# Both halves of an attention output in one PSUM bank, a fourth bank for scores, and the last loads issued early

## Chip, cores, metric

One Trainium2 chip, one of its cores. The metric is the device time of one execution in microseconds (us). The kernel before was timed three times: median 650.51 us (648.52 to 652.36).

## What is computed

A macaron block on x of shape (4, 1024, 128): half a mixture layer, attention, half a mixture layer, each on the layer norm of its input and added to it. The reference, cut:

```python
x = x + 0.5 * ffn(layernorm(x))       # gate = x @ gate_w.T + gate_b; top 2 of 8 experts per token
x = x + attn(layernorm(x))            # counts[e] over ALL tokens; out = sum_e counts[e] * relu(x @ W_e + b_e) / total
x = x + 0.5 * ffn(layernorm(x))
# attn: 16 heads of 8; latents of 64, up-projections, rotation of half of q and k,
# scores = q @ k.T / sqrt(8), causal softmax, y = att @ v, y @ Wc
```

The mixture weights every expert by how many of all 4096 tokens chose it, so no expert product of the second mixture can start before the gates of the last token are known.

## The kernel before

Five instruction streams are written out by hand, one per engine, and meet in semaphores; each engine works strictly in its order. The first mixture (f = 0), the attention's front (projections, rotation, splitting into bf16 parts) and the attention follow each other, then the second mixture (f = 2).

Attention runs over 16 groups n: 4 batches of 4 groups of 4 heads. A group has 36 slots s, 9 kinds of key and query pieces times 4 heads. At slot s TensorE issues the scores (L1212, 512 columns, into one of three banks `st_ps`), one unit of the maxima of a later group (L1194 masks, L1198 products, into one of three banks `work`, ten units ahead: `AHEAD`), and at even slots a part of the values (L1230): four fp32 matmuls, one per head, each of 32 weight columns that hold 8 value columns, a column of ones for the denominators and zeros. `LAG` is 8 slots: the values of the last kinds of group n are issued at slots 4 and 6 of group n + 1, and its own first at slot 8. VectorE reduces each maxima unit (L981). ScalarE turns scores into probabilities (L768), copies the turned maxima (L752) and, at slots 3 and 7 (`Y_COPY_SLOTS`), copies the two banks `y_ps` of the group before (queries 0 to 511 in bank 0, 512 to 1023 in bank 1) into `y_sb` (L759). GpSimd masks the diagonal tiles (L633) and stages the values (`v_st`, three buffers).

SP issues every DMA, in order. In a group: twelve loads of stacks for group n + 2 (L407, after a wait for the end of group n - 1), `store_y(n - 1)` with four DMAs that spread the denominators over 128 partitions (L431) and four that store the outputs (L435), a load of maxima, the store of the reciprocals (L441, after VectorE's `invert`), the second load of maxima.

In the last group there are no maxima. `load_outputs` (L457, L459) brings the outputs of one batch, all heads by 512 queries, and the reciprocals spread over rows, into one pair of buffers `y_t`, `rec_t` that all four batches share. VectorE divides (`divide_outputs`, L996), TensorE multiplies by Wc (`output_products`, L1241, at `OUTPUT_SLOTS`, two halves p a batch), VectorE adds to x (L1003) and takes statistics (L802 to L812), one batch after another. After it GpSimd's power (L516) gives the inverse deviations, VectorE normalizes (L819), and `ffn_front` turns chunks of 512 tokens: transposes (L1061), ScalarE's copies (L669, L672), gate products (L1068), their copy (L678) and their transposes (L1075). Batches 0 and 1 go first, then the last batch's output products, then batches 2 and 3. `add_gate_biases` and `expert_weights` pick the best two of all 32 tiles in 13 small VectorE operations (L832 to L867) and count (L868); the experts follow (L1118).

## Time and profile before

| | |
|---|---|
| time of the three runs, us | 652.36, 648.52, 650.51 |
| the profiled execution's own time, us | 648.27 |
| its span, first to last instruction, us | 646.5 |
| TensorE matmuls busy | 594.3 us (92%) |
| VectorE busy | 538.6 us (83%) |
| ScalarE busy | 394.5 us (61%) |
| GpSimd busy | 190.3 us (29%) |
| DMA | 34.40 MB, 53 GB/s |
| mean granted TensorE clock | 0.948 of full speed |
| chain that ended last | TensorE 77%, SP's queue 7%, VectorE 6%, DMA 4% |

Busy shares are means over stages. The span splits into the first mixture and the attention's front (0 to about 164 us), groups 0 to 14 (to 511), the last group (to about 544), the passage to the experts (to 583) and the experts of the second mixture. Matmuls are pipelined, so TensorE's busy time also holds short waits. Times in the rows are us from the span's start; "x4" is a count of instructions, and what stands in brackets is idle time before them and what ended it.

### The profile page before, as it was taken

What the parts mean: (1) busy time and instruction counts of PE and PEld (TensorE: products, weight loads), DVE (VectorE), ACT (ScalarE), POOL (GpSimd) and SP (SyncE); (2) the same over time, 40 slices, a digit from 0 to 9 for tenths busy, and PEclk for the clock granted to TensorE, in tenths of its full rate; (3) what the DMA queues carried; (4) which work ended last, traced back from release to release, by engine and by line L of the source; (5) the groups of instructions that cost most, each with busy time, mean ns of one, the idle gap of its engine ahead of it and who ended that gap; (6) DMA issues with size and microseconds to landing.
All of it is one profiled execution on the core that took longest, in us unless ns stands there. A gap on an engine that the chain in (4) does not pass through costs nothing.

```text
span 646.5 us, 14100 instructions
## 1 busy us (share of the span) xinstructions
PE 594.3 (92%) x5320; PEld 273.5 (42%) x5320; DVE 538.6 (83%) x1137; ACT 394.5 (61%) x783; POOL 190.3 (29%) x310
## 2 busy tenths in 40 slices
PE   1989998979999999999999999999999988559995
PEld 0445444633444444444444444444444343324442
DVE  6667987799899999999999999999999446545775
ACT  1700136830588888988988888898898946230000
POOL 4203585960122222222222222222222214100121
PEclk9979999985699999999999999999999988978999
DMA  9200000548201211211111121121110231200111
GB/s 281 57 1 1 1 1 0 124 119 224 75 25 39 60 37 29 60 46 25 54 53 37 37 60 41 26 60 46 27 52 12 69 110 39 70 0 16 34 32 49
DMA packets 28741, 34.40 MB, mean 53 GB/s; under 512 B 9985, under 2 KB 19969, under 8 KB 28673
## 3 DMA queue, kind: packets, MB, share of 16 engines
q1 hardware_dynamic: 28672, 33.50, 18.9%
q8 instruction: 42, 0.69, 0.4%
q14 instruction: 27, 0.21, 0.1%
HBM read 22.11 MB, written 10.75 MB: 51 GB/s over the span
## 4 chain that ended last, share of the span: by engine, by line
PE 77%; SPq 7%; DVE 6%; DMA 4%; ACT 2%; issue 2%; POOL 1%; POOLq 0%; DVEq 0%; ACTq 0%
PE banks L1230 24%; PE banks L1212 18%; PE banks L1118 18%; PE banks L1198 9%; SPq L398 3%; SPq L407 2%; PE banks L1194 2%; PE banks L1068 2%; PE banks L1061 1%; DMA acc<-rec_dram 1%; PE banks L1241 1%; PE banks L1181 1%; DVE pmax L981 1%; DVE stats L802 1%; DMA den<-y_sb 1%
## 5 line engine op out<-in xcount | busy, mean ns | idle before, releaser
L981 DVE TENSOR_REDUCE pmax<-banks 128x1 f32<-128x512 f32 (+2 forms) x576 | 350.0, 680 | 12.1 <-PE banks L1198 11.9
L768 ACT ACTIVATE prob<-banks 128x512 f32<-128x512 f32 x576 | 312.1, 606 | 57.8 <-PE banks L1212 51.0
L1198 PE MATMUL banks<-stack_k,stack_q 48*128 48x128 bf16 (+2 forms) x1280 | 195.4, 272 | 1.4 <-DVE pmax L981 1.4
L1212 PE MATMUL banks<-stack_q,stack_k 50*128 50x512 bf16 (+3 forms) x768 | 190.4, 332 | 0.9 <-DMA stack_q<-m_parts 0.7
L1230 PE MATMUL banks<-prob,v_st 128*32 128x256 f32 (+2 forms) x2304 | 184.9, 393 | 0.5 <-POOL prob L633 0.5
L633 POOL TENSOR_SCALAR_AFFINE_SELECT prob<-prob 128x512 f32<-128x512 f32 x128 | 80.2, 645 | 212.3 <-ACT prob L768 212.2
L1118 PE MATMUL banks<-ews,xnt_all 128*128 128x512 f32 x256 | 113.9, 607 | 2.8 <-DVE ews L878 2.8
L1212 PEld LDWEIGHTS banks<-stack_q,stack_k 50*128 50x128 bf16 x768 | 56.7, 94 | 131.2 <-ACT prob L768 109.2
L1198 PEld LDWEIGHTS banks<-stack_k,stack_q 48*128 48x128 bf16 x1280 | 87.5, 96 | 22.2 <-DVE pmax L981 13.0
L1118 PEld LDWEIGHTS banks<-ews,xnt_all 128*128 128x128 f32 x256 | 49.7, 195 | 64.7 <-issue 63.3
L921 DVE SCALAR_TENSOR_TENSOR x_sb<-banks,x_sb 128x512 f32<-128x512 f32 x64 | 43.8, 684 | 32.2 <-PE banks L1118 32.2
L1230 PEld LDWEIGHTS banks<-prob,v_st 128*32 128x32 f32 x2304 | 45.7, 108 | 53.1 <-issue 39.3
L557 POOL TENSOR_TENSOR x_sb<-x_sb,acc 128x512 f32<-128x512 f32 x16 | 20.3, 1266 | 118.1 <-DVE acc L921 118.0
L1194 PE MATMUL banks<-mask_k,mask_q 64*128 64x256 bf16 x256 | 51.7, 285 | 1.8 <-DMA stack_k<-parts_dram 1.7
L921 DVE SCALAR_TENSOR_TENSOR acc<-banks,acc 128x512 f32<-128x512 f32 x48 | 32.7, 681 | 0.0
L620 POOL CAST m_split<-neg_max 128x16 bf16<-128x16 f32 x32 | 6.3, 198 | 89.2 <-DVE neg_max L988 89.2
L1061 PE MATMUL banks<-ident,xn 128*128 128x128 f32 x72 | 14.8, 350 | 18.8 <-DVE xn L819 18.8
L1147 PE MATMUL banks<-xnt,w_qk 128*128 128x512 f32 x48 | 22.3, 601 | 2.5 <-DVE prob L962 2.2
L692 ACT ACTIVATE y_sb<-x_sb,shift,rstd 128x128 f32<-128x128 f32 x24 | 9.9, 483 | 22.8 <-POOL shift L568 22.8
L669 ACT COPY xnt<-banks 128x512 f32<-128x512 f32 x24 | 13.9, 585 | 15.8 <-PE banks L1061 15.8
L601 POOL TENSOR_TENSOR parts<-prob,parts 128x512 bf16<-128x512 f32 x16 | 21.3, 1352 | 0.9 <-ACT parts L716 0.6
L516 POOL TENSOR_TENSOR rstd<-var_eps,neg_half 128x8 f32<-128x8 f32 x8 | 13.9, 1755 | 25.6 <-DVE var_eps L810 25.6
(102 smaller groups left out, 393.4 us busy)
## 6 DMA issues: line engine op xcount, KB each, us to landing
stack_q<-parts_dram SPq DMA_DIRECT2D x32, 96.0 KB
stack_k<-parts_dram SPq DMA_DIRECT2D x32, 96.0 KB
parts_dram<-parts SPq DMA_DIRECT2D x3, 768.0 KB, 5.9
parts_dram<-parts SPq DMA_DIRECT2D x9, 256.0 KB, 6.3
x_sb<-x SPq DMA_DIRECT2D x4, 512.0 KB, 6.1
stack_q<-parts_dram SPq DMA_DIRECT2D x32, 64.0 KB
stack_k<-parts_dram SPq DMA_DIRECT2D x32, 64.0 KB
y_dram<-y_sb SPq DMA_DIRECT2D x64, 32.0 KB
```

What stands on the lines that cost most here:

```text
L601: nc.gpsimd.tensor_tensor(whole[:, 2, s, chunk_cols[p]], rest[p][s], whole[:, 1, s, chunk_cols[p]], ALU.subtract).then_inc(lo_ready, 1)
L633: ins = nc.gpsimd.affine_select(out=tiles, in_=tiles, compare_op=ALU.is_ge, fill=0.0, base=0, pattern=[[0, HG], [1, P]], channel_multiplie ...
L768: nc.scalar.activation(prob[:, s % N_PBUF, :], st_ps[index % N_RING][:], ACT.Exp, scale=SCALE).then_inc(exp_done, 1)
L921: nc.vector.scalar_tensor_tensor(out=total, in0=products, scalar=0.0, in1=total, op0=ALU.max, op1=ALU.add).then_inc(exp_used[f][s], 1)
L981: ins = nc.vector.tensor_reduce(pmax[:, j, qt:pieces[-1][0] + 1:step, c:c + 1], work[w][:].rearrange("p (a t) -> p a t", t=tiles * P), AX. ...
L1061: ins = nc.tensor.transpose(dst[:, t * P:(t + 1) * P], src[:, t, :], ident[:])
L1118: ins = nc.tensor.matmul(bank[4 * s + t][:], xnt_all[:, token:token + P], ews[:, 4 * s:4 * s + 4, :].rearrange("p e c -> p (e c)"), start= ...
L1147: nc.tensor.matmul(qk_ps[i], w_qk[:, i, :, :, :, :, :].rearrange("p s g h d j -> p (s g h d j)"), xnt[p][:], start=True, stop=True).then_i ...
L1194: nc.tensor.matmul(work[w][:].rearrange("p (a s t) -> p s a t", s=2, t=HALF_ROWS)[:, part, :, :], mask_q[own, part, :], mask_k[own, part, ...
L1198: ins = nc.tensor.matmul(work[w][:, col:col + tiles * P], stack_q[r][rows, j // 2, qt * P:(qt + 1) * P], stack_k[r][rows, j // 2, k0 * P:( ...
L1212: ins = nc.tensor.matmul(st_ps[index % N_RING][:, col:col + w], stack_k[r][rows, j // 2, kt * P:(kt + 1) * P], stack_q[r][rows, j // 2, q: ...
L1230: ins = nc.tensor.matmul(y_ps[q // CH][j * HROW:(j + 1) * HROW, q % CH:q % CH + w], v_st[r][:, kt, j, :], prob[:, (HG * b + j) % N_PBUF, c ...
```

## The change

- The outputs of both halves of the queries go into one bank, `y_ps = bank[0]`, 512 columns: within each head's 32 rows the first half takes rows 0 to 8, the second rows 16 to 24. The weights of the values are a 32-column window of 48 columns (`VPAD`) with the values in the middle; its place picks the rows, and the other rows get zeros added. One `start` clears the bank.
- ScalarE copies this bank once a group, at slot 6, after all values of the group. TensorE's first values of the next group wait for that copy (`y_copied`).
- Scores have four banks (`N_ST`). `v_st` has two buffers. `y_sb` is half as large.
- SP spreads the denominators with one DMA and stores the outputs with one (all 128 rows, so 256 KB where four stores of 32 KB stood).
- `load_outputs` has buffers of its own for each batch (`xnt_all`, `acc`, `ews`, `xnt`), and those of batches 0 to 2 are issued in SP's groups 11 to 13. VectorE divides all three batches ahead of the sums; the slots of the output products are 5, 9, 13, 17, 21, 25.
- After the last group the front takes batches 0 to 2 before the last batch's output products, and batch 3 after them. `best_two` runs for the first 24 tiles, and then for the last 8, whose gates lie in another bank. The normalized rows ahead of attention lie in `xnt_all`.

```diff
@@ -59,7 +59,12 @@
...
+N_ST = 4
...
+HALF_ROW = HROW // 2
+VPAD = HROW + HALF_ROW
...
-Y_COPY_SLOTS = (3, LAG - 1)
+Y_COPY_SLOT = LAG - 2
...
-OUTPUT_SLOTS = ((9, 11), (20, 22), (31, 33))
+OUTPUT_SLOTS = ((5, 9), (13, 17), (21, 25))
...
-        y_ps = bank[0:2]
-        st_ps = bank[2:5]
+        y_ps = bank[0]
+        out_ps = bank[0:2]
+        st_ps = bank[1:5]
...
+        counts_ps = bank[2]
...
+        gate_ps = {0: [bank[4]] * B, 2: [bank[4]] * (B - 1) + [bank[3]]}
...
-        v_st = [sb(f"v_st{r}", [P, KT, HG, HROW]) for r in range(N_RING)]
+        v_st = [sb(f"v_st{r}", [P, KT, HG, VPAD]) for r in range(2)]
...
-        y_sb = [sb(f"y_sb{r}", [P, T]) for r in range(N_RING)]
-        xn_second = xn + [y_sb[i // 2][:, i % 2 * CH:(i % 2 + 1) * CH].rearrange("p (t c) -> p t c", c=C)
-                          for i in range(2 * PAIRS - 2)]
...
+        y_sb = [sb(f"y_sb{r}", [P, CH]) for r in range(N_RING)]
...
+        xn_second = [xnt_all[:, n * CH:(n + 1) * CH].rearrange("p (t c) -> p t c", c=C) for n in range(2 * PAIRS)]
...
+        y_t = [[xnt_all[:, b * T + p * CH:b * T + (p + 1) * CH] for p in range(2)] for b in range(B)]
+        ews_flat = ews[:].rearrange("p e c -> p (e c)")
+        rec_t = [[acc[p][:] for p in range(2)], [ews_flat[:, p * CH:(p + 1) * CH] for p in range(2)],
+                 [xnt[p][:] for p in range(2)], [acc[p][:] for p in range(2)]]
...
+        y_dram = nc.dram_tensor("y_dram", [N_GROUP, P, CH], F32, kind="Internal").ap()
@@ -423,17 +431,13 @@
...
             def store_y(n, r):
-                sp.wait_ge(y_copied, 2 * n + 2)
+                sp.wait_ge(y_copied, n + 1)
                 apart(sp, sp_passed)
                 atleast(sp, rec_ready, n)
-                for j in range(HG):
-                    sp.dma_start(den[j * HROW:(j + 1) * HROW, :],
-                                 y_sb[r][j * HROW + DH:j * HROW + DH + 1, :].rearrange(
-                                     "a (k e) -> a k e", e=DEN_W)).then_inc(den_loaded, 16)
-                for j in range(HG):
-                    sp.dma_start(y_dram[ds(n, 1), j, :, :].rearrange("a r t -> (a r) t"),
-                                 y_sb[r][j * HROW:j * HROW + DH, :]).then_inc(y_written[r], 16)
+                sp.dma_start(den[:], y_sb[r][DH:P:HALF_ROW, :].rearrange("a (k e) -> a k e", e=DEN_W)).then_inc(
+                    den_loaded, 16)
+                sp.dma_start(y_dram[n], y_sb[r][:]).then_inc(y_written[r], 16)
@@ -441,31 +445,25 @@
...
+            y_rows = y_dram.rearrange("(b g) (j h r) t -> b (g j) h r t", b=B, h=2, r=HALF_ROW)
...
                 for p in range(2):
-                    reached(sp, attn_ready[p], it)
-                    sp.dma_start(y_t[p], y_rows[it, :, p * CH:(p + 1) * CH]).then_inc(y_loaded[p], 16)
-                    reached(sp, y_norm[p], it)
-                    sp.dma_start(rec_t[p][:], rec_rows[it:it + 1, :, p * CH:(p + 1) * CH].rearrange(
-                        "a h t -> h a t").broadcast_to([H, DH, CH])).then_inc(y_loaded[p], 16)
+                    sp.dma_start(y_t[it][p], y_rows[it, :, p, 0:DH, :]).then_inc(y_loaded[it][p], 16)
+                    sp.dma_start(rec_t[it][p], rec_rows[it:it + 1, :, p * CH:(p + 1) * CH].rearrange(
+                        "a h t -> h a t").broadcast_to([H, DH, CH])).then_inc(y_loaded[it][p], 16)
...
-                if last == 0:
-                    outputs_written((B - 1) * G)
-                    reached(sp, y_written[free_r], 16 * HG * len(range(free_r, N_GROUP, N_RING)))
-                    load_outputs(0)
...
-                if last == 0:
-                    for it in range(1, B - 1):
-                        load_outputs(it)
+                if 1 < last < B + 1:
+                    outputs_written(n)
+                    load_outputs(B - last)
...
             outputs_written(N_GROUP)
+            sp.wait_ge(attn_added[1], 2)
             load_outputs(B - 1)
...
                 split_last(n, n % 2)
-            def stage_values(n, r):
-                atleast(pool, pv_done, N_BATCH * (n - 2))
-                nc.gpsimd.tensor_copy(v_st[r][:, :, :, 0:DH], v_all[:, ds(n, 1), :, :].rearrange(
+            def stage_values(n):
+                atleast(pool, pv_done, N_BATCH * (n - 1))
+                nc.gpsimd.tensor_copy(v_st[n % 2][:, :, :, HALF_ROW:HALF_ROW + DH], v_all[:, ds(n, 1), :, :].rearrange(
@@ -749,14 +749,13 @@
...
-            def copy_outputs(n, r, turn, h):
-                act.wait_ge(pv_done, N_BATCH * n + (N_BATCH - 2 if h == 0 else N_BATCH))
-                if h == 0:
-                    reached(act, y_written[r], 16 * HG * turn)
-                nc.scalar.copy(y_sb[r][:, h * CH:(h + 1) * CH], y_ps[h][:]).then_inc(y_copied, 1)
+                nc.scalar.copy(m_parts[h][:], st_ps[index % N_ST][0:4 * KT, 0:P]).then_inc(m_copied, 1)
+            def copy_outputs(n):
+                act.wait_ge(pv_done, N_BATCH * (n + 1))
+                reached(act, y_written[n % N_RING], 16 * (n // N_RING))
+                nc.scalar.copy(y_sb[n % N_RING][:], y_ps[:]).then_inc(y_copied, 1)
...
-                    for h in range(2):
-                        if s == Y_COPY_SLOTS[h] and not first:
-                            copy_outputs(n - 1, (r - 1) % N_RING, turn - (r == 0), h)
+                    if s == Y_COPY_SLOT and not first:
+                        copy_outputs(n - 1)
...
-            for h in range(2):
-                copy_outputs(N_GROUP - 1, (N_GROUP - 1) % N_RING, (N_GROUP - 1) // N_RING, h)
-            front(2, 0, B - 2)
-            front(2, B - 2, B)
+            copy_outputs(N_GROUP - 1)
+            front(2, 0, B - 1)
+            front(2, B - 1, B)
@@ -826,22 +823,35 @@
...
+            def best_two(f, tiles):
+                add_gate_biases(f, tiles)
+                one_hot_of_best(gates[:, tiles, :], first[:, tiles, :], tiles)
+                link(nc.vector.scalar_tensor_tensor(out=gate_tmp[:, tiles, :], in0=first[:, tiles, :], scalar=-BIG,
+                                                    in1=gates[:, tiles, :], op0=ALU.mult, op1=ALU.add))
+                one_hot_of_best(gate_tmp[:, tiles, :], second[:, tiles, :], tiles)
+                link(nc.vector.tensor_tensor(first[:, tiles, :], first[:, tiles, :], second[:, tiles, :], ALU.add))
@@ -992,8 +997,8 @@
             def divide_outputs(it):
                 for p in range(2):
-                    reached(v, y_loaded[p], 32 * (it + 1))
-                    nc.vector.tensor_tensor(y_t[p], y_t[p], rec_t[p][:], ALU.mult).then_inc(y_norm[p], 1)
+                    v.wait_ge(y_loaded[it][p], 32)
+                    nc.vector.tensor_tensor(y_t[it][p], y_t[it][p], rec_t[it][p], ALU.mult).then_inc(y_norm[p], 1)
@@ -1018,12 +1023,13 @@
                 if last:
                     for it in range(B - 1):
                         divide_outputs(it)
+                    for it in range(B - 1):
+                        add_outputs(it, work)
                         if it == 0:
                             invert(n - 1)
-                        add_outputs(it, work)
             def invert(n):
-                v.wait_ge(den_loaded, 16 * HG * (n + 1))
+                v.wait_ge(den_loaded, 16 * (n + 1))
                 atleast(v, rec_written, 16 * n)
                 nc.vector.reciprocal(rec[:], den[:]).then_inc(rec_ready, 1)
@@ -1035,16 +1041,18 @@
             v.wait_ge(means_ready[2], B - 1)
-            for it in range(B):
-                if it == B - 2:
-                    divide_outputs(B - 1)
-                    add_outputs(B - 1, y_ps)
-                    v.wait_ge(means_ready[2], B)
+            for it in range(B - 1):
                 for p in range(2):
                     normalize(2, it, p)
                 if it == 0:
                     invert(N_GROUP - 1)
-            add_gate_biases(2)
+            divide_outputs(B - 1)
+            add_outputs(B - 1, out_ps)
+            v.wait_ge(means_ready[2], B)
+            for p in range(2):
+                normalize(2, B - 1, p)
+            best_two(2, slice(0, (B - 1) * KT))
+            best_two(2, slice((B - 1) * KT, N_TILE))
             expert_weights(2)
             experts(2)
@@ -1223,13 +1231,14 @@
...
                 if b == 0:
                     pe.wait_ge(v_st_ready, n + 1)
-                if b < 2:
-                    atleast(pe, y_copied, 2 * n - 1 + b)
+                    atleast(pe, y_copied, n)
                 kt, q, w, col = PARTS[b][i]
+                place = HALF_ROW * (1 - q // CH)
                 for j in range(HG):
-                    ins = nc.tensor.matmul(y_ps[q // CH][j * HROW:(j + 1) * HROW, q % CH:q % CH + w],
-                                           v_st[r][:, kt, j, :], prob[:, (HG * b + j) % N_PBUF, col:col + w],
-                                           start=(kt == 0 and i == 0), stop=False, skip_group_check=True)
+                    ins = nc.tensor.matmul(y_ps[j * HROW:(j + 1) * HROW, q % CH:q % CH + w],
+                                           v_st[n % 2][:, kt, j, place:place + HROW],
+                                           prob[:, (HG * b + j) % N_PBUF, col:col + w],
+                                           start=(b == 0 and i == 0), stop=False, skip_group_check=True)
@@ -1282,10 +1291,10 @@
...
-            ffn_front(2, 0, B - 2)
+            ffn_front(2, 0, B - 1)
             for p in range(2):
-                output_products(B - 1, p, y_ps)
-            ffn_front(2, B - 2, B)
+                output_products(B - 1, p, out_ps)
+            ffn_front(2, B - 1, B)
             experts(2)
```

## Rows read from the trace of the kernel before

**Rows 1.** Stretches (length; busy PE, PEld, DVE, ACT, POOL; PEclk; DMA): steady, last group:

```profile
257.29:280.35 23.06, 22.99 (x294) 10.38 (x298) 22.39 (x40) 20.36 (x41) 6.11 (x13) 1.00 0.16 43
...
526.00:540.00 14.00, 12.48 (x105) 6.90 (x105) 8.12 (x27) 6.81 (x13) 2.51 (x3) 0.88 0.34 113
```

**Rows 2.** Timeline of VectorE in that group (start, us, instructions, idle before):

```profile
258.66 5.47 DVE L981 TENSOR_REDUCE pmax<-banks 128x4 f32<-128x512 f32 x9 [0.25 <-PE banks L1198]
...
270.17 5.47 DVE L981 TENSOR_REDUCE pmax<-banks 128x4 f32<-128x512 f32 x9 [0.35 <-PE banks L1198]
```

**Rows 3.** Timeline of ScalarE in the same group, slots 4 to 12:

```profile
261.37 0.58 ACT L759 COPY y_sb<-banks 128x512 f32<-128x512 f32 x1
...
261.83 2.08 ACT L768 ACTIVATE prob<-banks 128x512 f32<-128x512 f32 x4
...
264.22 2.26 ACT L768 ACTIVATE prob<-banks 128x512 f32<-128x512 f32 x4
```

**Rows 4.** Timeline of TensorE in the same group: slots 6, 8, 8 and 12:

```profile
262.12 0.64 PE L1230 MATMUL banks<-prob,v_st 128*32 128x256 f32 x8
...
263.00 0.33 PE L1212 MATMUL banks<-stack_q,stack_k 50*128 50x384 bf16 x1
...
263.55 0.64 PE L1230 MATMUL banks<-prob,v_st 128*32 128x256 f32 x8
...
265.95 0.39 PE L1212 MATMUL banks<-stack_q,stack_k 50*128 50x512 bf16 x1
```

**Rows 5.** Timeline of TensorE in the last group:

```profile
510.94 0.39 PE L1212 MATMUL banks<-stack_q,stack_k 50*128 50x512 bf16 x2
...
527.52 1.21 PE L1241 MATMUL banks<-wc_sb,y_sb 128*128 128x128 f32 x8 [2.94 <-DVE y_sb L996]
...
530.21 1.96 PE L1241 MATMUL banks<-wc_sb,y_sb 128*128 128x128 f32 x8
...
541.19 0.39 PE L1212 MATMUL banks<-stack_q,stack_k 50*128 50x512 bf16 x1
...
543.07 1.07 PE L1230 MATMUL banks<-prob,v_st 128*32 128x256 f32 x16 [0.49 <-POOL prob L633]
```

**Rows 6.** Chain that ended last (start, us, what), last group to experts:

```profile
532.74 0.32 PE banks L1212 x2
...
533.06 0.57 PE banks L1230 x8
...
552.56 4.95 DMA acc<-rec_dram
...
580.60 0.62 DVE counts L868
...
582.94 1.19 PE banks L1118
```

**Rows 7.** Waits of SP's queue: us in total, times, longest:

```profile
SPq L407 <- PE banks L1212: 45.1, 13, 3.5
```

**Rows 8.** Timeline of TensorE after the last group:

```profile
555.30 0.41 PE L1075 MATMUL banks<-ident,prob 8*128 8x8 f32 x4 [0.33 <-ACT prob L678]
...
558.27 1.16 PE L1241 MATMUL banks<-wc_sb,y_sb 128*128 128x128 f32 x8 [0.24 <-DVE y_sb L996]
...
564.18 2.14 PE L1061 MATMUL banks<-ident,xn 128*128 128x128 f32 x8 [4.75 <-DVE xn L819]
...
574.14 0.41 PE L1075 MATMUL banks<-ident,prob 8*128 8x8 f32 x4 [0.33 <-ACT prob L678]
```

**Rows 9.** Timeline of ScalarE in the first front after the last group:

```profile
550.54 0.59 ACT L669 COPY xnt<-banks 128x512 f32<-128x512 f32 x1 [0.46 <-PE banks L1061]
...
552.42 0.59 ACT L669 COPY xnt<-banks 128x512 f32<-128x512 f32 x1 [0.26 <-PE banks L1061]
```

**Rows 10.** Timeline of GpSimd: the last power operation:

```profile
562.98 1.70 POOL L516 TENSOR_TENSOR rstd<-var_eps,neg_half 128x8 f32<-128x8 f32 x1 [15.15 <-DVE var_eps L810]
```

**Rows 11.** Timeline of VectorE: the last reduction of maxima:

```profile
506.28 0.22 DVE L988 TENSOR_REDUCE neg_max<-pmax 128x16 f32<-128x64 f32 x1
```

More of the change, by code:

```diff
@@ L341, in build @@
         m_loaded = sem("m_loaded")
-        y_loaded = sem2("y_loaded")
+        y_loaded = [[sem(f"y_loaded{b}_{p}") for p in range(2)] for b in range(B)]
         y_norm = sem2("y_norm")
@@ L348, in build @@
         start_at_one = []
-        for pair in (v_ready, v_used, y_loaded, y_norm, y_written, attn_ready, attn_added):
+        for pair in (v_ready, v_used, y_norm, y_written, attn_ready, attn_added):
             start_at_one += pair
@@ L1100, in experts @@
                 pe.wait_ge(cnt_ready[f], 1)
[L1101 removed]
+                nc.tensor.matmul(counts_ps[:, 0:E], ones[:], counts[:], start=True, stop=True).then_inc(cnt_sum[f], 1)
                 for p in range(2):
```

80 lines of the change are left out of this document (36 added, 44 removed).

## The prediction

> **What bounds the kernel now.** I read the page for the stages first, then the busy time of one steady group, then each engine's order of work in that group, and last the chain that ended last from the last group to the experts. The attention runs 16 groups, and from the second to the fourteenth each takes the same 23.06 us (one of eleven windows that agree within 0.01) [rows 1]. In it VectorE is busy 22.39 us, ScalarE 20.36 us, and TensorE shows 22.99 us, which is not all streaming, since short waits hide between overlapping matmuls. VectorE, which reduces 36 units a group for the maxima of the group ahead, stands still twice, 0.25 and 0.35 us, both times for TensorE's maxima products [rows 2]. So VectorE and TensorE bound the period together and ScalarE has 2.7 us to spare.
>
> Two short holds of TensorE by ScalarE are seen in a group. At slot 8 the scores start at 263.00, 0.06 us after an exponential ends: the row of four from 261.83 steps by (2.08 - 0.60) / 3 = 0.49, so its second ends at about 262.94 [rows 3, 4]. At slot 12 they start at 265.95, just after the third exponential of the row from 264.22 [rows 3, 4]. Each costs at most 0.1 us. The ring of three score banks is therefore not what bounds the steady group.
>
> The last group is different. It has no maxima left and its first scores issue at 510.95, yet its values end at V = 543.07 + 1.07 = 544.14 [rows 5]: 33.2 us. TensorE stands behind an output product that waits 2.94 us for VectorE's division, which had waited for a load, and the clock has fallen when it goes on (granted 0.88 from 526 to 540 against 1.00 in the steady group [rows 1]): a product that takes 1.16 us elsewhere takes 1.96 [rows 5, 8]. From V to the experts at 582.94 it is another 38.8 us [rows 6], almost all of it one chain: copy, loads, division, product, statistics, four chunks of the front, thirteen gate operations. After that nothing changes.
>
> **Part 1: one bank, one copy, four score banks (steady groups).** The values' matmuls keep their count and width (32 weight columns, some of them zero), so TensorE's work is unchanged. ScalarE loses one copy of the two, 0.58 us alone and about 0.49 in the row of exponentials. ScalarE is not the bound, so this alone gives nothing. The larger ring takes away the hold at slot 12, 0.1 us. At slot 8 the mask product that follows the scores waits for VectorE as well: the nine reductions from 258.66 step by 0.60, the seventh ends at 262.94 [rows 2], so TensorE cannot get past 263.00 there either.
>
> What is added is a wait: the first values of a group (slot 8) now write the bank that ScalarE must first have copied, and the copy cannot start before the last values of the group before (slot 6) end. Behind that wait on TensorE stand the scores and maxima of slots 9 to 13, and VectorE waits for those. The rows give 263.55 - (262.12 + 0.64) = 0.79 us between the two [rows 4]. The copy takes 0.58, and two signals take some 0.06 each by the slot-8 row: 0.70 if ScalarE is free. It may not be: slot 6's exponential, the third from 261.83, starts at 262.81; without the copy at 261.37 ahead of it, it moves up by 0.46 at most, to 262.35, and less if the scores of slot 5 hold it. If it starts at 262.49 or later the copy follows 0.49 behind, at 262.98, ends at 263.56, and TensorE goes on at 263.62 against 263.55. I take this 0.07 us of new wait less 0.1 for slot 12: -0.03 us a group, **-0.5 us** over 14 groups. The ends: -0.1 a group (no new wait), -1.4 in all; and +0.6 a group (the whole copy exposed) over 15 groups, +9.
>
> In the Trainium skill, "PSUM — Partial Sum Buffer", section "PSUM bank collisions raise a hardware error", TensorE must not write a bank and quadrant while ScalarE reads it, whichever columns each touches. By that rule the copy and the values can never overlap in one bank, which speaks against this change; the kernel before never shows the case, as its first copy (261.37) reads one bank while values go to the other. By the rule the sum stays at -0.5 if ScalarE is on time and becomes the rival below if it is late.
>
> The two transfers in place of eight on SP, and the larger store, lie on a queue that waits 45.1 us in 13 places, 3.5 us the longest, for the end of the previous group before it loads stacks [rows 7]. The early loads of three batches (four DMAs each) go at the ends of groups 11 to 13, behind both loads of the maxima and ahead of the stack loads; even at 0.8 us an issue they fit those 3.5 us, and the stacks have over a group of slack. If that cover were gone it would cost 2 us in three groups. Zeroing the value stacks and the place of the normalized rows ahead of attention change no engine's load to speak of: 0.
>
> **Part 2: the last group.** The loads are there long before, and VectorE, whose last maximum is written at 506.5 [rows 11], has over 4 us until the group begins for six divisions of 512 columns, each some 0.6 like a reduction of as many [rows 2]: all are made before slot 5 needs the first. The 2.94 us stall goes, and with it the low clock that follows it (0.8 on one product). That alone is about 4 us. Then the pace: a pair of slots costs TensorE 0.32 + 0.57 = 0.89 us [rows 6] and ScalarE 2 x 0.49 = 0.98; a product adds 1.16 on TensorE [rows 8]; from the last scores to V it is 544.14 - 541.19 = 2.95 us [rows 5], a chain of exponential, mask and values that stays. With 0.98 for all 18 pairs: 17.6 + 7.0 + 2.95 = 27.6 us; with 0.89, where TensorE is behind after a product: 16.0 + 7.0 + 2.95 = 25.9. What is late next is VectorE's sums and statistics, but a batch of them has eight slots and two products, about 6 us, for some 4.3 us of work (the 3.55 of part 3 and one more sum). Against 33.2 the gain is 5.6 to 7.3; I take **-6.2**, nearer the slower pace, as ScalarE's 0.49 is what that group shows between products. Ends: -4 and -7.5.
>
> **Part 3: the end.** From V, the front for the first two batches ended at 555.71, V + 11.6 [rows 8]. It now takes three batches: two more chunks at 552.42 - 550.54 = 1.88 us [rows 9], so V + 15.3. Batch 3's data are divided by then: even with the old transfers the last load lands at 557.51, V + 13.4 [rows 6]. So the fewer transfers of the last group are hidden and worth nothing on the path; they come due if the front of six chunks were over 2 us shorter. Then: two products 2.3 (V + 17.6); from the end of the products to the power operation 562.98 - 559.43 = 3.55 [rows 8, 10]; the power 1.70 [rows 10], so far hidden by the normalizing of batch 2 and now exposed; 1.2 to the first transpose, as 564.18 follows the power's start by that; the front of two chunks in place of four, 574.55 - 564.18 - 2 x 1.88 = 6.6 [rows 8]. The gate operations for 24 tiles run beside that front. Before, 13 operations on 256 columns ran from the last transpose to the counts, 580.60 - 574.55 = 6.05 or 0.465 each [rows 6, 8]; for the last 8 tiles they have 64 columns, and a reduction of 64 takes 0.22 [rows 11]; with 0.04 between, 3.4 in all. From the counts to the experts 2.34 stay [rows 6]. Sum: 17.6 + 3.55 + 1.7 + 1.2 + 6.6 + 3.4 + 2.3 = 36.4 against 38.8: **-2.4**. The 13 operations on 192 columns, 0.36 + 0.04 each (by width between 0.22 and 0.42) or 5.2, start when batch 3 is normalized and end about with the front; if they are late by 1 us, that is lost. Ends: -1 and -4.
>
> **The sum.** -0.5 - 6.2 - 2.4 = -9.1 us. The profiled execution took 648.27 us (span 646.5 and 1.8 around it), so it would take 639.2. The median of the runs, 650.51, stands 2.2 above it, which gives 641.4; I say 641.
>
> **The rivals.** (a) The copy becomes a wait (the slower side). A ring of four lets ScalarE fall one more slot behind before TensorE feels it. The copy is queued behind those exponentials, so each slot of lag adds 0.49 us to the 0.07. One slot: 0.56 x 15 = 8.4 us, total about 650, no change. Two slots: 1.05 x 15 = 15.8, less 8.6 from the end, about 658. It turns slower from (9 + 3.3) / 15 = 0.8 us a group. Against it: ScalarE is busy 20.36 of 23.06 and loses a copy, and it idles between pairs. 0.07 for no change, 0.05 for slower. (b) The fourth bank frees TensorE, and VectorE's 0.25 + 0.35 us vanish: 0.6 x 14 = 8.4 more, 633. For it: the period would be VectorE's 22.4. Against it: both gaps stand behind value products of 384 columns beside masked units, and TensorE is there held by its own stream. 0.10. (c) The last group keeps its pace, since products wait for sums and statistics instead of loads: only the stall and the low clock go, -4, and the end gives -1: 645.5. 0.13. The forecast, 637 to 645: 0.65.
>
> The range reaches from (b) at its upper edge to (c): 633 to 646. A measurement of this kernel can tell about 0.5%, 3.3 us, from no change. Faster by more than that: the forecast, (b) and (c), 0.88; within it 0.07; slower 0.05.
>
> **What would show it.** Steady groups of 23.0 us with TensorE's first values of a group right behind ScalarE's copy, and the same two idle gaps of VectorE; below 22.6 would be (b), above 23.5 would be (a). In the last group no output product waits for a division, and values end 25 to 28 us after its first scores. In the tail the output products of batch 3 start when TensorE's front is over, not when the load lands, the power operation stands alone on the path, and 13 short gate operations follow the last transposes. If TensorE's products of the last group wait for sums, or the operations on 24 tiles end after the front, parts 2 and 3 are wrong there.

## The result, and the profile after

The changed kernel takes 648.29 us (median, 644.5 to 650.9) against 651.26 us (648.5 to 653.1) of the kernel before on the same chips: a ratio of 0.9941, with a 95% interval of 0.9922 to 0.9960. That is 3.0 us less, where 9 had been forecast. Its profiled execution took 646.13 us (span 644.4, granted clock 0.946) against 648.27 and 646.5.

Times of one kernel, either of the two, spread over some 5 to 6 us here, and the granted clock of a whole run goes with them (about 0.948 in the quick ones, 0.936 in the others). So the stages of the profiles are compared one by one. A group is counted from its first score product to the first of the next; V is the end of the last value product.

| profile of | first group | steady, each | before the last | last, to V | V to experts | rest | span |
|---|---|---|---|---|---|---|---|
| kernel before | 24.81 | 23.06 | 21.88 | 33.19 | 38.80 | 63.60 | 646.5 |
| changed kernel | 26.47 | 23.21 | 23.92 | 28.33 | 34.91 | 63.66 | 644.4 |
| difference | +1.66 | +0.15 (x13: +2.0) | +2.04 | -4.86 | -3.89 | +0.06 | -2.1 |

The first group also begins 0.9 us later (165.35 against 164.47). The last group and the end gave 8.75 us; 6.6 were lost ahead of them, in three places where the forecast had -0.5.

Stretches of the changed kernel (start and end, length; busy PE, PEld, DVE, ACT, POOL; granted clock, DMA share, GB/s): two of the first group, a steady group, the end of the group before the last, the last group.

```profile
165.00:173.00 8.00, 7.65 (x47) 3.50 (x47) 6.52 (x13) 5.44 (x10) 1.05 (x3) 0.50 0.26 86
173.00:181.00 8.00, 8.00 (x80) 2.98 (x78) 5.46 (x9) 4.72 (x10) 1.22 (x2) 0.67 0.05 16
423.95:447.16 23.21, 23.05 (x295) 10.36 (x291) 22.48 (x39) 20.08 (x40) 6.10 (x13) 1.00 0.22 66
511.00:517.50 6.50, 4.70 (x39) 1.13 (x39) 4.87 (x8) 3.88 (x9) 3.40 (x4) 0.74 0.02 4
517.52:545.85 28.33, 27.09 (x277) 12.05 (x273) 11.85 (x61) 20.70 (x40) 6.69 (x10) 1.00 0.04 12
```

**Steady groups.** Against [rows 1] VectorE and TensorE are as busy as before and the group is 0.15 us longer. Timelines of TensorE, ScalarE and VectorE in that group, slots 6 to 8, where [rows 3, 4] show the same place:

```profile
427.61 0.64 PE L1238 MATMUL banks<-prob,v_st 128*32 128x256 f32 x8
...
429.19 0.64 PE L1238 MATMUL banks<-prob,v_st 128*32 128x256 f32 x8
...
428.45 0.59 ACT L758 COPY y_sb<-banks 128x512 f32<-128x512 f32 x1
...
424.15 5.47 DVE L986 TENSOR_REDUCE pmax<-banks 128x4 f32<-128x512 f32 x9 [0.25 <-PE banks L1206]
...
435.81 5.47 DVE L986 TENSOR_REDUCE pmax<-banks 128x4 f32<-128x512 f32 x9 [0.35 <-PE banks L1206]
```

The copy starts 0.20 us after the last values of the group before end (428.25), ends at 429.04, and the first values follow 0.15 us behind it. From values to values it is 429.19 - 428.25 = 0.94 us, against 0.79 in [rows 4]: the 0.15 by which the group grew. VectorE's two idle gaps are those of [rows 2].

**The group before the last.** VectorE, GpSimd and TensorE around the second turn of the last group's maxima (start, us, instructions, idle before and who ended it):

```profile
510.95 0.22 DVE L993 TENSOR_REDUCE neg_max<-pmax 128x16 f32<-128x64 f32 x1
...
511.35 1.22 DVE L1001 TENSOR_TENSOR xnt_all<-xnt_all,acc 128x512 f32<-128x512 f32 x2
...
511.24 0.79 POOL L620 CAST m_split<-neg_max 128x16 bf16<-128x16 f32 x1 [2.57 <-DVE neg_max L993]
512.11 0.54 POOL L622 TENSOR_TENSOR m_split<-neg_max,m_split 128x16 bf16<-128x16 f32 x1
...
512.80 0.27 PE L1189 MATMUL banks<-ident_bf,m_split 128*32 128x128 bf16 x1 [1.81 <-POOL m_split L622]
512.81 1.11 PE L1238 MATMUL banks<-prob,v_st 128*32 128x256 f32 x8
```

VectorE starts the early divisions (L1001) while GpSimd splits the maxima. The cast of 16 columns takes 0.79 us and the subtraction 0.54; in the kernel before they take 0.20 and 0.22, and TensorE stands half as long:

```profile
506.56 0.20 POOL L620 CAST m_split<-neg_max 128x16 bf16<-128x16 f32 x1 [2.57 <-DVE neg_max L988]
506.85 0.22 POOL L622 TENSOR_TENSOR m_split<-neg_max,m_split 128x16 bf16<-128x16 f32 x1
...
507.21 0.22 PE L1181 MATMUL banks<-ident_bf,m_split 128*32 128x128 bf16 x1 [0.91 <-POOL m_split L622]
```

In the changed kernel it stands 1.81 us, and the values behind it run at half the pace (1.11 for what takes 0.64): the granted clock of the stretch is 0.74.

**The last group.** TensorE:

```profile
519.30 0.39 PE L1220 MATMUL banks<-stack_q,stack_k 50*128 50x512 bf16 x2
519.62 0.64 PE L1238 MATMUL banks<-prob,v_st 128*32 128x256 f32 x8
520.19 0.39 PE L1220 MATMUL banks<-stack_q,stack_k 50*128 50x512 bf16 x1
520.50 1.16 PE L1250 MATMUL banks<-wc_sb,xnt_all 128*128 128x128 f32 x8
521.59 0.39 PE L1220 MATMUL banks<-stack_q,stack_k 50*128 50x512 bf16 x1
521.91 0.64 PE L1238 MATMUL banks<-prob,v_st 128*32 128x256 f32 x8
522.48 0.39 PE L1220 MATMUL banks<-stack_q,stack_k 50*128 50x512 bf16 x3
523.35 0.64 PE L1238 MATMUL banks<-prob,v_st 128*32 128x256 f32 x8 [0.47 <-ACT y_sb L758]
```

No output product waits any more; the 2.94 us of [rows 5] and the low clock behind them are gone. A pair of slots without a product takes 520.19 - 519.30 = 0.89 us, one with a product 522.48 - 520.19 = 2.29. The copy's wait shows here as 0.47 us.

**The end.** TensorE, GpSimd and VectorE from V (545.85) to the experts, where [rows 8, 10] were:

```profile
547.60 0.66 PE L1069 MATMUL banks<-ident,xn 128*128 128x128 f32 x4 [1.75 <-DVE xn L816]
...
559.37 0.41 PE L1083 MATMUL banks<-ident,prob 8*128 8x8 f32 x4 [0.33 <-ACT prob L678]
559.71 2.05 PE L1250 MATMUL banks<-wc_sb,xnt_all 128*128 128x128 f32 x16
568.21 2.15 PE L1069 MATMUL banks<-ident,xn 128*128 128x128 f32 x8 [6.45 <-DVE xn L816]
...
573.80 1.15 PE L1083 MATMUL banks<-ident,prob 8*128 8x8 f32 x8
...
580.76 2.04 PE L1126 MATMUL banks<-ews,xnt_all 128*128 128x512 f32 x2 [1.08 <-DVE ews L883]
...
565.31 1.64 POOL L516 TENSOR_TENSOR rstd<-var_eps,neg_half 128x8 f32<-128x8 f32 x1 [15.70 <-DVE var_eps L807]
...
573.78 0.36 DVE L854 TENSOR_TENSOR first<-first,second 128x192 f32<-128x192 f32 x1
575.09 0.23 DVE L830 TENSOR_TENSOR gates<-banks,gb 128x64 f32<-128x64 f32 x1 [0.95 <-PE banks L1083]
...
578.43 0.61 DVE L873 TENSOR_REDUCE counts<-first 128x8 f32<-128x256 f32 x1
```

The batch's products follow the six-chunk front at once, the power operation stands alone on the path, the operations on 24 tiles end 0.95 us before they could delay anything, and the short ones on 8 tiles take (578.43 - 575.09) / 13 = 0.257 each.

One wait is gone that the forecast did not look at. VectorE takes the reciprocal of the last denominators (`invert`) between the normalizing of the first batch and that of the second. This reciprocal, and TensorE's transposes of the second batch, first in the kernel before (V = 544.14), then in the changed one:

```profile
548.50 0.35 DVE L1028 RECIPROCAL rec<-den 128x32 f32<-128x32 f32 x1 [1.66 <-DMA den<-y_sb]
...
549.85 0.66 PE L1061 MATMUL banks<-ident,xn 128*128 128x128 f32 x4 [0.38 <-DVE xn L819]
```

```profile
548.54 0.35 DVE L1034 RECIPROCAL rec<-den 128x32 f32<-128x32 f32 x1
...
550.16 0.66 PE L1069 MATMUL banks<-ident,xn 128*128 128x128 f32 x4
```

Before, VectorE waited 1.66 us for the last of four transfers of the denominators. With one transfer it goes on at once, and the transposes start 4.31 us behind V in place of 5.71.

### The profile page after: what moved, and what is told of

The parts are those of the page before. It is cut to its first block, busy times and chain, and to the rows that moved or that the text cites. A ratio compares the mean times of both kernels' runs of the same rounds, so it can differ in the third digit from the quotient of the medians.

```text
span 644.4 us, 13986 instructions
## 1 busy us (share of the span) xinstructions
PE 595.9 (92%) x5320; PEld 272.4 (42%) x5320; DVE 541.9 (84%) x1150; ACT 389.6 (60%) x767; POOL 190.2 (30%) x308
## 4 chain that ended last, share of the span: by engine, by line
PE 81%; SPq 6%; DVE 5%; issue 3%; ACT 2%; DMA 2%; POOL 1%; POOLq 0%; DVEq 0%; ACTq 0%
PE banks L1238 25%; PE banks L1220 19%; PE banks L1126 18%; PE banks L1206 9%; PE banks L1076 3%; SPq L406 3%; SPq L415 2%; PE banks L1202 2%; PE banks L1069 2%; PE banks L1250 1%; PE banks L1189 1%; DVE stats L799 1%; PE banks L1083 1%; DMA x_sb<-x 1%; DMA parts_dram<-parts 1%
## 5 line engine op out<-in xcount | busy, mean ns | idle before, releaser
L1220 PEld LDWEIGHTS banks<-stack_q,stack_k 50*128 50x128 bf16 x768 | 54.5, 95 | 128.4 <-ACT prob L767 104.1
L692 ACT ACTIVATE xnt_all<-x_sb,shift,rstd 128x128 f32<-128x128 f32 x32 | 13.2, 483 | 37.4 <-POOL shift L568 37.4
L1069 PE MATMUL banks<-ident,xn 128*128 128x128 f32 x64 | 12.9, 340 | 20.7 <-DVE xn L816 20.7
L816 DVE TENSOR_SCALAR xn<-x_sb,means,rstd 128x128 f32<-128x128 f32 x64 | 17.3, 342 | 8.6 <-issue 6.2
L669 ACT COPY xnt<-banks 128x512 f32<-128x512 f32 x24 | 13.9, 584 | 15.3 <-PE banks L1069 15.3
```

The source lines that it names most:

```text
L1069: ins = nc.tensor.transpose(dst[:, t * P:(t + 1) * P], src[:, t, :], ident[:])
L1220: ins = nc.tensor.matmul(st_ps[index % N_ST][:, col:col + w], stack_k[r][rows, j // 2, kt * P:(kt + 1) * P], stack_q[r][rows, j // 2, q:q ...
```

## The experiments

Five questions: is the copy's wait the 0.15, do the early divisions cost the 2.0, what is the fourth bank worth, what are the early loads and the new end worth, and is the first group's 1.66 the change's at all? The stages that the profiles of the runs gave:

| profile of | first group | steady | before the last | last | V to experts | span |
|---|---|---|---|---|---|---|
| after_again | 26.91 | 23.21 | 24.44 | 29.23 | 35.60 | 647.0 |
| values_late | 24.69 | 23.21 | 23.82 | 27.74 | 35.55 | 642.4 |
| divide_after_turn | 24.86 | 23.21 | 21.92 | 28.33 | 34.90 | 640.7 |
| three_banks | 24.85 | 23.21 | 24.02 | 28.82 | 36.01 | 643.5 |
| two_y_banks | 24.83 | 23.05 | 24.04 | 28.28 | 34.92 | 639.9 |
| two_y_banks_2 | 25.81 | 23.06 | 23.81 | 29.49 | 34.91 | 641.6 |
| two_y_and_div | 26.64 | 23.05 | 21.87 | 28.28 | 36.22 | 639.5 |
| two_y_and_div_2 | 26.58 | 23.06 | 21.87 | 28.28 | 36.16 | 641.0 |
| late_loads | 24.84 | 23.21 | 21.55 | 34.92 | 35.87 | 647.3 |
| old_end | 26.74 | 23.21 | 24.47 | 29.22 | 37.38 | 647.2 |
| before_again | 24.69 | 23.07 | 21.88 | 33.28 | 38.38 | 647.2 |
| before_third | 27.55 | 23.07 | 21.88 | 33.51 | 38.33 | 649.8 |

**after_again: the changed kernel unaltered.**

> The changed kernel unaltered, for a second profile. Theory A (the late clock in the first group is chance): its first group is not again 26.5 us with the granted clock at 0.5 until about 178 us; it can be 24.8 as before, and the time then falls by up to 1.7 us. Theory B (the change itself delays it): 26.3 to 26.6 us again. In both, the steady groups stand at 23.2 us each, the next-to-last group at 23.9 and the last at 28.3.

648.27 us (ratio 0.9942 [0.9916, 0.9968]). The first group took 26.91 us. That alone fits theory B; divide_after_turn and late_loads, whose code differs only behind the first group, took 24.86 and 24.84, and speak for A. The group before the last and the last took 1.4 us more than in the first profile, as the clock stayed low longer behind the pause (0.78 over the first 5 us of the last group, against 1.00).

**before_again and before_third: the kernel before unaltered.**

> The kernel before, for a second profile. If the late rise of the clock in the first group is chance and no work of the change, this kernel can show it too: its first group takes 24.8 us or 26.5 to 26.9. From the last values to the experts 38.8 us, or up to 1.3 more where the clock is low there.

> The kernel before, for a third profile, with the same expectation: the first group 24.8 us or 26.5 to 26.9, steady groups 23.06, the next-to-last 21.9, the last about 33.2, and from the last values to the experts 38.8 to 40.1 us.

648.89 and 651.55 us, first groups of 24.69 and 27.55. The second is longer than the expected 26.5 to 26.9, and from V to the experts both took some 38.35, under the expected 38.8. Stretches of before_third, where the changed kernel has 0.50 and 0.67:

```profile
165.00:173.00 8.00, 8.00 (x51) 3.73 (x55) 6.45 (x12) 5.55 (x11) 1.06 (x3) 0.50 0.27 87
173.00:181.00 8.00, 8.00 (x64) 2.73 (x57) 4.81 (x8) 3.99 (x8) 1.22 (x2) 0.54 0.04 14
```

The kernel before can show the late rise too, later than the changed one did, and divide_after_turn and late_loads show the early one. So the 1.66 us of the first group need no work of the change: the profile of before that the forecast started from had the early rise (0.97 of the clock granted from 173 to 181). Whether the change makes the late rise more frequent can't be told from one profile in three against three in five, and what decides when it rises stays open.

**values_late: the first values one slot later.**

```diff
-            for slot in (HG * b + LAG + 2 * i,) if slot % N_SLOT == s]
+            for slot in (HG * b + LAG + 2 * i + (b == 0 and i == 0),) if slot % N_SLOT == s]
```

> The first value products of a group are issued one slot later (slot 9 in place of 8), so that the scores and the maxima of one more slot stand between the copy of the outputs and the product that waits for it. Theory A (the steady groups became 0.15 us longer because TensorE waits for the one copy): they go from 23.21 to about 23.06 us, 13 times 0.15 = 2 us less in all, ratio to the changed kernel 0.997. Theory B (the longer group comes from elsewhere, such as the wider stride of the weights, the two large transfers or GpSimd): 23.2 us a group, no change.

645.22 us, ratio 0.9910 [0.9874, 0.9945], but the steady groups stayed at 23.21: as theory B had it. The trace says why that reading would have been too quick. TensorE, slot 9 of the steady group that begins at 421.30:

```profile
426.29 0.33 PE L1220 MATMUL banks<-stack_q,stack_k 50*128 50x384 bf16 x1
426.43 0.28 PE L1202 MATMUL banks<-mask_k,mask_q 64*128 64x256 bf16 x1
...
426.97 0.64 PE L1238 MATMUL banks<-prob,v_st 128*32 128x256 f32 x8
```

The wait for the copy is gone, yet slot 9 takes 426.97 - 426.29 = 0.68 us to its values where the changed kernel needs 0.46 from its scores to the next slot's (429.76 to 430.22). Its mask product starts at 426.43, 0.06 after the eighth of VectorE's row of reductions ends (421.50 + 7 x 0.599 + 0.68 = 426.37): TensorE came early enough to run into VectorE. One wait took the place of the other, and the experiment couldn't tell the two theories apart. In the last group, with no maxima, the same edit gave 28.33 - 27.74 = 0.59 us.

**three_banks: the fourth score bank taken away.**

```diff
-N_ST = 4
+N_ST = 3
-        st_ps = bank[1:5]
+        st_ps = bank[2:5]
```

> The changed kernel with three banks for scores, as before the change, all else kept. Theory A (the fourth bank is off the path in the steady groups): 23.2 us a group as with four, and at most 1 us more in the last group, where the scores wait for exponentials: 0 to 1 us more in all. Theory B (the fourth bank is what lets TensorE run ahead over the copy): 23.35 to 23.5 us a group, 2 to 4 us more in all.

647.04 us, ratio 0.9936 [0.9909, 0.9964]. Steady groups 23.21 as with four banks, the last 28.82 against 28.33. The fourth bank is worth 0.5 us in the last group and nothing before it.

**two_y_banks: that bank for the outputs instead, in turn.**

```diff
-N_ST = 4
+N_ST = 3
-        y_ps = bank[0]
-        st_ps = bank[1:5]
+        y_ps = bank[0:2]
+        st_ps = bank[2:5]
-                nc.scalar.copy(y_sb[n % N_RING][:], y_ps[:])
+                nc.scalar.copy(y_sb[n % N_RING][:], y_ps[n % 2][:])
-                    atleast(pe, y_copied, n)
+                    atleast(pe, y_copied, n - 1)
-                    ins = nc.tensor.matmul(y_ps[j * HROW:(j + 1) * HROW, q % CH:q % CH + w],
+                    ins = nc.tensor.matmul(y_ps[n % 2][j * HROW:(j + 1) * HROW, q % CH:q % CH + w],
```

> The changed kernel with three banks for scores, and the bank so freed as a second bank for the queries' outputs, used in turn by odd and even groups: no product waits for the copy of its own bank. Theory A (the copy's wait is what made the steady group 0.15 us longer, and one slot's delay only moved TensorE onto a wait for VectorE's reduction): the first values start at 5.08 us of the group in place of 5.24, right behind the maxima, a steady group takes 23.05 us, the last one 27.8 in place of 28.3; 2.0 + 0.5 = 2.5 us less in all. Theory B (something else in the change, such as the stride of the value weights, sets 23.21): 23.2 us a group.

642.01 us, ratio 0.9867 [0.9831, 0.9903]. A steady group, and TensorE and ScalarE at the place shown above (the group begins at 419.95):

```profile
421.03:444.08 23.05, 22.98 (x293) 10.45 (x291) 22.38 (x40) 20.07 (x39) 6.10 (x14) 1.00 0.26 77
...
425.03 0.64 PE L1238 MATMUL banks<-prob,v_st 128*32 128x256 f32 x8
...
424.45 0.59 ACT L758 COPY y_sb<-banks 128x512 f32<-128x512 f32 x1
```

The copy stands where it stood, and the values start while it is at its end (425.03 against 425.04), 5.08 us into the group. The period is that of the kernel before, 23.05: the copy's wait is the 0.15 us a group. The expected 27.8 us of the last group missed by 0.5: what the absent wait gives there, the missing fourth score bank takes.

**divide_after_turn: the early divisions held until the maxima are split.**

```diff
                 if last:
+                    v.wait_ge(m_lo, 2 * N_GROUP)
                     for it in range(B - 1):
                         divide_outputs(it)
```

> VectorE holds the six early divisions until GpSimd has split the last group's second set of maxima, some 0.5 us. Theory A (the divisions slowed the split, this held the second turn of the maxima, and TensorE's pause then cost clock): the split's two operations take 0.20 and 0.22 us again, the turn is issued about 0.9 us after the negated maxima in place of 1.85, the clock stays at 1.00 and the next-to-last group takes 21.9 to 22.3 us in place of 23.92; 1.6 to 2 us less in all, ratio to the changed kernel 0.997. Theory B (the masks after it, slowed as well, or another wait hold the group): it stays above 23.2 us and the time within 0.6 us.

644.25 us, ratio 0.9891 [0.9854, 0.9929]. GpSimd, VectorE and TensorE:

```profile
509.65 0.20 POOL L620 CAST m_split<-neg_max 128x16 bf16<-128x16 f32 x1 [2.57 <-DVE neg_max L993]
509.93 0.22 POOL L622 TENSOR_TENSOR m_split<-neg_max,m_split 128x16 bf16<-128x16 f32 x1
...
510.19 1.73 DVE L1001 TENSOR_TENSOR xnt_all<-xnt_all,acc 128x512 f32<-128x512 f32 x2 [0.34 <-POOL m_split L622]
...
510.30 0.22 PE L1190 MATMUL banks<-ident_bf,m_split 128*32 128x128 bf16 x1 [0.90 <-POOL m_split L622]
510.31 0.64 PE L1239 MATMUL banks<-prob,v_st 128*32 128x256 f32 x8
```

The split takes 0.20 and 0.22 us again, TensorE stands 0.90 instead of 1.81, the values behind keep their 0.64, and the group takes 21.92 us against 23.92. The last group is unchanged at 28.33: a wait of 0.34 us on VectorE took 2.0 off the path. GpSimd's masks behind it are as slow as in the changed kernel (2.21 for two), and cost nothing.

**two_y_and_div: both edits.**

> Two banks for the outputs in turn, three for scores, and the early divisions held until GpSimd's second split of the last group's maxima. If the two costs are separate, they add: steady groups 23.05 us, the next-to-last 21.8, the last 27.8; 2.5 + 2 = 4.5 us less than the changed kernel, 643.7 to 644 by medians. If VectorE's division after the split only moves the pause into the last group, that one becomes 1 to 2 us longer and the sum is 2.5 us.

> The kernel with two output banks in turn and three score banks, once more, beside the next one on the same chip. Steady groups 23.05 us, next-to-last 24.0, last 28.3 (three score banks cost the last group the 0.5 us that the missing copy wait gives). Median 641.5 to 644, by how often the first group keeps the low clock (24.8 us or 26.6).

> The same with the early divisions held until the split. Theory A (the two gains add, and the first measurement of this kernel was higher by chance of the clock in the first group and after the last): next-to-last group 21.9 us, median 1 to 2 us below the kernel without the hold. Theory B (what the next-to-last group gains, the clock takes back behind the last group, where this kernel took 36.2 us to the experts against 34.9): the medians agree within 0.5 us, and the stretch from the last values to the experts is above 36 us again.

With both edits 644.01 us (ratio 0.9886 [0.9850, 0.9921]) and, beside the other on one chip, 641.76 (0.9877 [0.9850, 0.9905]) against 642.91 for two_y_banks_2 (0.9877 [0.9855, 0.9898]). In the stages the gains add: 23.05 and 21.87. In the time the second edit doesn't show: beside the other on one chip its median is 1.15 us lower (theory A) at an equal ratio, in the earlier pair, also on one chip, it was 2.00 us higher than that of two_y_banks, and the stretch behind V is above 36 us both times, as theory B had it. With both edits that stretch is 36.2 us against 34.9, and both profiles had the late clock in the first group besides (1.8 us). Whether the hold brings that fall of the clock on, or it is chance, these runs don't settle: divide_after_turn has the hold without the fall, and after_again, values_late and three_banks the fall without the hold. The second edit's 2 us are shown for the stage, not for the whole. In two_y_banks_2, which expected 28.3, the last group took 29.49 us, with a clock of 0.65 in its first 5 us. Either version takes less time than both kernels, 1.1 to 1.3% less than the kernel before.

**late_loads: the loads of three batches back at the head of the last group.**

```diff
+                if last == 0:
+                    outputs_written((B - 1) * G)
+                    for it in range(B - 1):
+                        load_outputs(it)
                 if last >= 2:
...
-                if 1 < last < B + 1:
-                    outputs_written(n)
-                    load_outputs(B - last)
```

> The changed kernel with the loads of the outputs of the first three batches back at the head of the last group. Theory A (the loads' time is what the last group lost before the change): the next-to-last group takes 21.9 us, as no early division slows GpSimd, and the last one waits at its first output product for load and division, 30 to 32 us in place of 28.3: 0 to 2 us more in all. Theory B (separate buffers alone, without early loads, are enough): the last group stays within 1 us of 28.3 and the whole becomes 1 to 2 us faster.

652.13 us, ratio 1.0013 [0.9983, 1.0043]: the whole gain is gone. VectorE and TensorE in the last group (513.1 to 548.0):

```profile
516.07 0.69 DVE L1001 TENSOR_TENSOR xnt_all<-xnt_all,acc 128x512 f32<-128x512 f32 x1 [6.67 <-DMA acc<-rec_dram]
...
516.81 1.16 PE L1250 MATMUL banks<-wc_sb,xnt_all 128*128 128x128 f32 x8 [0.60 <-DVE xnt_all L1001]
...
527.35 2.05 PE L1250 MATMUL banks<-wc_sb,xnt_all 128*128 128x128 f32 x8 [3.54 <-DVE x_sb L1008]
```

The last group takes 34.92 us, more than the 30 to 32 expected. The first division waits 6.67 us for its load; the long stall, 3.54 us, is for a sum, since VectorE takes all six divisions before the first sum and each waits for its own load. The group before the last takes 21.55, without divisions beside the split: with VectorE's work in this order the early loads give 6.6 us and lose 2.4 of them ahead.

**old_end: the old order behind the last group.**

```diff
-            front(2, 0, B - 1)
-            front(2, B - 1, B)
+            front(2, 0, B - 2)
+            front(2, B - 2, B)
...
-            best_two(2, slice(0, (B - 1) * KT))
-            best_two(2, slice((B - 1) * KT, N_TILE))
+            best_two(2, slice(0, N_TILE))
```

(with the same bounds on TensorE, the last batch's division and sum ahead of batch 2's normalizing, and one bank for all gates)

> The changed kernel with the old order after the last group: a front of four chunks, the last batch's output products, a front of four chunks, and the thirteen gate operations on all 32 tiles at the end. Theory A (the new order of the end is worth what the two profiles differ by): from the end of the last values to the experts it takes 37.8 to 38.8 us in place of 34.9 to 36.0, 2.5 to 3.9 us more. Theory B (most of that gain came from the two transfers and the load that the last batch no longer waits for): at most 1 us more.

648.74 us, ratio 0.9954 [0.9928, 0.9980]; by the medians no difference to the changed kernel can be told. From V to the experts it took 37.38 us, with a low clock behind V. The profiles with that low clock and the new order have 35.55 to 36.22, so the new order is worth 1.2 to 1.8 us, which lies between theory A (2.5 to 3.9) and theory B (at most 1). The rest of the step from 38.3 to 38.8 is seen at the output products: they end at V + 13.75 here, at V + 14.59 to 15.30 in the three profiles of before.

## Why the prediction missed, step by step

**Part 1, the steady groups: wrong.** Forecast -0.03 us a group (0.4 in 14 groups, written as 0.5), measured +0.15, 13 times: 2.0 lost where 0.5 was to be won. The copy was placed to 0.02 us: slot 6's exponential starts 4.02 us into the group (forecast 262.49, or 4.03), the copy at 4.50 (4.52), its end 5.09 (5.10). What failed is two sizes. The step "two signals take some 0.06 each" took the signal of an exponential to the scores for that of the copy to the values, which is 0.15. And "the larger ring takes away the hold at slot 12, 0.1 us" counted a hold that wasn't one: the scores of slot 12 follow the product that turns the maxima by 0.17 us in the kernel before (265.78 to 265.95), and by 0.16 to 0.17 with three banks or four [three_banks, values_late]. In three_banks no exponential ends there, the nearest one 0.31 us earlier. The missing copy on ScalarE, the two transfers and the earlier loads in groups 11 to 13 were put at nothing, rightly: two_y_banks has all three at the old period.

The rule of the Trainium skill on a bank and quadrant that was weighed there ("PSUM — Partial Sum Buffer", section "PSUM bank collisions raise a hardware error") isn't tried by any run: in every kernel here values and copy of the same bank are kept apart by a wait, 0.15 us in the changed one.

**Part 2, ahead of the last group: wrong, and not in the sum at all.** "All are made before slot 5 needs the first" came true, but the six divisions were costed at nothing because VectorE had time. The resource that decides is shared with GpSimd: its cast of 0.20 us becomes 0.79 and ends at 512.03, 0.05 us behind the first of the two divisions shown (511.35 to 511.98), and the subtraction ends 0.08 behind the second (512.57). The turn was 0.9 us late, TensorE's pause was twice as long, and the clock fell: 2.04 us, of which divide_after_turn gives back 2.00.

The Trainium skill, "SBUF — State Buffer", section "Who interferes with whom", says that a VectorE instruction with two inputs in SBUF contends with a GpSimd instruction that reads SBUF, and calls the lock on the ports that they share exclusive. The trace agrees: the cast ends only behind the division, though it started 0.11 us ahead of it, and the other 31 casts of the changed kernel, beside VectorE's reductions out of PSUM, take 0.20.

**Part 2, the last group: right in kind, the term for a product too small.** The stall and the low clock went, the clock is 1.00 throughout, no product waits for a division, and from the last scores to V it is 2.94 us (forecast 2.95). Measured 28.33 us, -4.86, where 27.0 was forecast, between 25.9 and 27.6 for the two paces. TensorE kept the quicker one, 0.89 us a pair, so the 25.9 is what the rest adds to. "A product adds 1.16 on TensorE": it adds 2.29 - 0.89 = 1.40, since two slots' scores, which otherwise run together in 0.32 us, are now issued apart; 6 x 0.24 = 1.4 us. The copy's wait adds 0.5 that the steady-group term left out, and one value product near the end waits 0.29 for a mask: 28.1 in all.

**Part 3, the end: right in kind, but a wait taken for hidden was on the path.** Forecast -2.4, measured -3.9, nearly at the edge that was given (-4). Products to power 3.55 (forecast 3.55), power 1.64 (1.70), to the transposes 1.26 (1.2), front of two chunks 6.74 (6.6), gate operations 3.34 (3.4), counts to experts 2.33 (2.34); with the ones on 192 columns at 0.36 as forecast. The term that differs is the six-chunk front, which ends 13.9 us behind V instead of 15.3. The step that failed is "the fewer transfers of the last group are hidden and worth nothing on the path". It looked at the loads of the last batch alone; the 11.6 us that the term was built on held VectorE's wait for the four transfers of the denominators. Without it the second batch's transposes start 5.71 - 4.31 = 1.40 us earlier, and that is the whole difference: 11.57 + 2 x 1.88 - 13.93 = 1.40. The gain here is larger than forecast by work that was put at nothing, so that part of it is luck. This is read from the rows; no run puts the four transfers back alone.

The wait also hid the clock. In the kernel before the first front ends at V + 11.57 in all three profiles, with a granted clock of 0.76 from V + 2 to V + 8 in the first and of 1.00 in before_again and before_third, where TensorE waits longer for the normalizing (1.33 and 1.32 us against 0.38). In the changed kernel the clock shows: after_again, with 0.72, ends its front at V + 15.5, near the forecast by chance.

**The sum.** To the forecast's -9.1 come 2.5 (steady groups), 2.0 (divisions), 1.3 (last group), -1.5 (end) and 2.5 (the start 0.9 us later, the first group 1.66 longer), 6.8 in all: -2.3, beside the -2.1 of the spans. The last 2.5 lie within what the kernel before shows by itself: in its three profiles the attention starts at 164.47 to 165.48, and the first group takes 24.69 to 27.55. Of the rivals, (a) named the copy as the danger but priced it by slots of lag on ScalarE, of which there were none; (b), by which the fourth bank frees VectorE's gaps, is refuted by three_banks and by the gaps, which stayed; (c), by which products wait for sums and statistics, didn't come, as no product waits for one.

## What to carry to other kernels

Work moved into an engine's idle time is free only if what that engine shares with others is idle too: list which engine's short operations stand beside it and who waits for them. Where two engines both fill the period, a new wait of 0.1 us is paid in full in every round, and moving the waiting instruction can just trade it for the other engine's wait; a second buffer took it away, and the bank for it was free since three score banks sufficed in the steady groups (they cost 0.5 us in the last one). A wait counted as hidden must be followed into every queue that stands in strict order behind it: four small transfers that nobody on the path seemed to need held VectorE's next work. Before one profile is taken as the base of a sum, look where its clock rose and fell: here 1 to 3 us of it were chance.

## What was not expected of the hardware

A 16-column cast on GpSimd took 0.79 us beside a two-input division on VectorE and 0.20 beside reductions. The divisions in turn took up to 1.11 us beside GpSimd's masks and 0.69 alone [late_loads], the masks 1.08 against 0.64. From the end of the first mask on the two take turns [changed kernel]: the divisions end at 514.23 and 515.27, 0.54 us behind the masks that end at 513.69 and 514.73, and the second mask ends 0.50 us behind the first of these divisions.

After V TensorE stands 1.75 us, and the clock behind that falls in some profiles and not in others with the same instructions. The same 6 us from V + 2 on, first the changed kernel, then after_again:

```profile
547.85:553.85 6.00, 5.63 (x30) 2.29 (x28) 5.16 (x20) 5.30 (x11) 1.76 (x2) 1.00 0.48 141
```

```profile
548.84:554.84 6.00, 5.63 (x22) 2.03 (x21) 4.11 (x16) 4.44 (x8) 1.76 (x2) 0.72 0.46 141
```

Where it falls, the six-chunk front ends 1.0 to 1.6 us later (V + 14.9 to 15.5). At its lower level, 0.50 or 1.2 GHz, a mean of 0.72 over 6 us makes 0.28 x 6 / 0.5 = 3.4 us of it. What decides is open.
